# Local attention: the second half of an item's scores behind head mixing and token shift, and the residual sum ahead of the maxima

## The diff under test

On TensorE, the scores of item p - 1 are cut in four parts. The mask and the parts 0 and 1 stay where the scores were, behind the weighing of the values; the parts 2 and 3, with the semaphore that announces the scores, come behind head mixing and token shift of item p - 2 and ahead of the down product. The weighing of the values is written in four parts too, but called one after the other, so its order stays. On VectorE, the residual sum (`add_attention`) comes ahead of the maxima.

```diff
--- before.py
+++ after.py
@@ -1070,10 +1070,10 @@
                 squared_length(p, 1)
                 seed(p)
                 cosines(p, 1)
+            if exists(p - 2):
+                add_attention(p - 2)
             if exists(p - 1):
                 maximum(p - 1)
-            if exists(p - 2):
-                add_attention(p - 2)
             if exists(p):
                 sines(p, 1)
             if exists(p - 2):
@@ -1107,26 +1107,29 @@
                                            rq[:, i % 2, x, c * P:(c + 1) * P], C.ident[:, :])
             last.then_inc(*PE(i, "qkT", x))
 
-        def scores(i):
+        def scores_mask(i):
             t = i % NT
             eng.wait_ge(*A.at(i, "kT"))
             for b in range(2):
                 nc.tensor.matmul(C.bank(SCORES + b), C.ident_bf[:, :],
                                  mask[:, int(t > 0), :].unsqueeze(1).to_broadcast([P, 4, P]), start=True, stop=True)
-            for s in range(4):
-                for w in range(W):
-                    for half in range(W):
-                        for j in range(2):
-                            for r in range(2):
-                                b = r ^ half
-                                c = s + 4 * b if W == 2 else s
-                                row, at = 64 * half + WIN * j, (2 * w + j) * WIN
-                                last = nc.tensor.matmul(
-                                    ps[row:row + WIN, SCORES + b, s * P + w * SPAN:s * P + (w + 1) * SPAN],
-                                    qT[r * E:(r + 1) * E, c, at:at + WIN],
-                                    kT[r * E:(r + 1) * E, c, t * P + at:t * P + at + SPAN],
-                                    start=False, stop=True, skip_group_check=True)
-            last.then_inc(*PE(i, "S"))
+
+        def scores(i, s):
+            t = i % NT
+            for w in range(W):
+                for half in range(W):
+                    for j in range(2):
+                        for r in range(2):
+                            b = r ^ half
+                            c = s + 4 * b if W == 2 else s
+                            row, at = 64 * half + WIN * j, (2 * w + j) * WIN
+                            last = nc.tensor.matmul(
+                                ps[row:row + WIN, SCORES + b, s * P + w * SPAN:s * P + (w + 1) * SPAN],
+                                qT[r * E:(r + 1) * E, c, at:at + WIN],
+                                kT[r * E:(r + 1) * E, c, t * P + at:t * P + at + SPAN],
+                                start=False, stop=True, skip_group_check=True)
+            if s == 3:
+                last.then_inc(*PE(i, "S"))
 
         def turn_probs(i):
             eng.wait_ge(*G.at(i, "probs"))
@@ -1135,10 +1138,11 @@
                                            pr[:, h * P:(h + 1) * P], C.ident[:, :])
             last.then_inc(*PE(i, "pT"))
 
-        def weigh_values(i):
-            eng.wait_ge(*A.at(i, "pT"))
-            eng.wait_ge(moved[i % 2], moved_by[i])
-            for c in range(CH):
+        def weigh_values(i, part):
+            if part == 0:
+                eng.wait_ge(*A.at(i, "pT"))
+                eng.wait_ge(moved[i % 2], moved_by[i])
+            for c in range(part * CH // 4, (part + 1) * CH // 4):
                 for j in range(2):
                     for w in range(W):
                         for r in range(2):
@@ -1148,7 +1152,8 @@
                             last = nc.tensor.matmul(ps[r * E:(r + 1) * E, O + w, c * n + WIN * j:c * n + WIN * (j + 1)],
                                                     v[:, (2 * c + r) * E:(2 * c + r + 1) * E],
                                                     pT[keys, slab, row:row + WIN], start=True, stop=True)
-            last.then_inc(*PE(i, "O"))
+            if part == 3:
+                last.then_inc(*PE(i, "O"))
 
         def mix_heads(i):
             wo = layers[i // NT]["wo"]
@@ -1222,16 +1227,22 @@
                     eng.wait_ge(*A.at(0, "exp"))
                 turn_unit(p - 1, 1)
             if exists(p - 2):
-                weigh_values(p - 2)
+                for part in range(4):
+                    weigh_values(p - 2, part)
             if exists(p - 1):
                 if p == 1:
                     eng.wait_ge(filled, FILLED)
-                scores(p - 1)
+                scores_mask(p - 1)
+                scores(p - 1, 0)
+                scores(p - 1, 1)
             if exists(p - 2):
                 mix_heads(p - 2)
                 if p < ITEMS:
                     eng.wait_ge(*V.at(p, "sin", 0))
                 shift_tokens(p - 2)
+            if exists(p - 1):
+                scores(p - 1, 2)
+                scores(p - 1, 3)
             if exists(p - 3):
                 if p > ITEMS:
                     eng.wait_ge(*V.at(p - 4, "y"))
```

## What the kernel has to compute

```python
q, k, v = split(h @ wqkv)                     # heads of 64
q, k = rotary(l2norm(q) * qs, l2norm(k) * ksc)
sim = einsum('bhwid,bhwjd->bhwij', bq * 8, bk2)   # a window sees itself and the one before
attn = softmax(where(mask, -max, sim))
o = einsum('bhwij,bhwjd->bhwid', attn, bv2)
x = x + o @ wo
h = layernorm(shift_token(x))
a, g = split(h @ w1 + b1)
x = x + (a * gelu(g)) @ w2 + b2
```

## The kernel as it stood

| | |
|---|---|
| median of 3 runs | 1178.58 us (1174.35 to 1193.57) |
| the profiled execution | 1182.58 us, span 1180.8 us |
| spans of the 8 cores | 1160.0 to 1180.8 us |
| mean granted TensorE clock | 0.866 (slowest core) to 0.903 |
| TensorE busy | 934.5 us, 79% |
| VectorE busy | 802.3 us, 68% |
| ScalarE busy | 608.9 us, 52% |
| GpSimd busy | 594.2 us, 50% |

### One profiled run, no edit

One profiled execution on the slowest core, in us unless ns is written; L12 is line 12 of the kernel. 1 busy time (PEld: TensorE's weight loads), 2 busy tenths in 40 slices (PEclk: granted clock), 3 DMA queues, 4 the chain that ended last, 5 costly groups with the idle time before them and its releaser, 6 DMA issues. The chain is left out here.

```text
span 1180.8 us, 27532 instructions; the slowest of 8 cores (1160.0 to 1180.8 us)
## 1 busy us (share of the span) xinstructions
PE 934.5 (79%) x11457; PEld 747.6 (63%) x11457; DVE 802.3 (68%) x1639; ACT 608.9 (52%) x1376; POOL 594.2 (50%) x644
## 2 busy tenths in 40 slices
PE   6897668999888888887996699679878866867643
PEld 4675456878777777776776556556756645546532
DVE  3665566887688678776782454568834687588766
ACT  2542356777677667766675166358853511221131
POOL 2342276676677676766672045367721424476000
PEclk8898777888899889989997799869988987979875
DMA  7000011021211212122101300001024000000000
GB/s 248 2 1 1 1 49 56 20 69 38 87 38 54 72 37 85 41 72 58 30 24 60 121 25 1 1 14 25 19 79 176 1 0 1 1 1 1 1 0 9
DMA packets 12765, 47.79 MB, mean 40 GB/s; under 512 B 1696, under 2 KB 2720, under 8 KB 11744
## 3 DMA queue, kind: packets, MB, share of 16 engines
q1 hardware_dynamic: 12640, 46.02, 12.4%
HBM read 32.12 MB, written 0.26 MB: 27 GB/s over the span
## 5 line engine op out<-in xcount | busy, mean ns | idle before, releaser
L800 POOL TENSOR_TENSOR l0ffn_rotated<-l0ffn_rotated,l0ffn_r 128x1024 f32<-128x1024 f32 x48 | 113.7, 2369 | 54.1 <-DVE l0ffn_r L979 54.1
L1099 PE MATMUL ps<-l0ffn_wqkv_upper,l0ffn_hT 128*128 128x512 f32 x288 | 105.2, 449 | 20.8 <-DVE l0ffn_r L979 10.8
L806 POOL TENSOR_TENSOR l0ffn_rotated<-l0ffn_rotated,l0ffn_rn 128x1024 f32<-128x1024 f32 x48 | 106.1, 2210 | 3.3
L888 ACT ACTIVATE l0ffn_pr<-ps,l0ffn_negmax 128x64 f32<-128x64 f32 x384 | 81.0, 361 | 40.7 <-DVE l0ffn_negmax L1000 40.7
L1099 PEld LDWEIGHTS ps<-l0ffn_wqkv_upper,l0ffn_hT 128*128 128x128 f32 x288 | 54.6, 210 | 31.8 <-DVE l0ffn_r L979 11.7
L1124 PE MATMUL ps<-l0ffn_kT,l0ffn_qT 64*32 64x64 f32 x3072 | 43.2, 238 | 35.1 <-issue 35.1
L1159 PE MATMUL ps<-weights,l0ffn_aoT 128*128 128x128 f32 x384 | 62.4, 328 | 6.3 <-ACT l0ffn_aoT L899 4.8
L1124 PEld LDWEIGHTS ps<-l0ffn_kT,l0ffn_qT 64*32 64x32 f32 x3072 | 35.5, 111 | 49.5 <-issue 49.4
L311 PE MATMUL ps<-ones,ident 128*128 128x128 f32 x288 | 46.7, 339 | 24.6 <-DVE bn_st L258 24.6
L1159 PEld LDWEIGHTS ps<-weights,l0ffn_aoT 128*128 128x128 f32 x384 | 57.0, 235 | 9.5 <-issue 6.2
L971 DVE TENSOR_TENSOR l0ffn_rotated<-ps,l0ffn_tables_scaled 128x1024 f32<-128x1024 f32 x48 | 58.4, 1218 | 6.3 <-ACT l0ffn_squares L872 5.3
(11 more groups left out here) (478 smaller groups left out, 2820.2 us busy)
## 6 DMA issues: line engine op xcount, KB each, us to landing
l0ffn_values_shifted<-l0ffn_values SPq DMA_DIRECT2D x24, 384.0 KB, 3.5
weights<-in_l0ffn_mlp SPq DMA_DIRECT2D x6, 537.0 KB, 7.1
weights<-in_l0ffn_q SPq DMA_DIRECT2D x6, 512.0 KB, 5.2
weights<-in_l0ffn_k SPq DMA_DIRECT2D x6, 512.0 KB, 5.3
weights<-in_l0ffn_v SPq DMA_DIRECT2D x6, 512.0 KB, 5.2
weights<-in_l0ffn_out SPq DMA_DIRECT2D x6, 512.0 KB, 6.5
l0ffn_values_shifted<-l0ffn_values SPq DMA_DIRECT2D x18, 128.0 KB, 3.6
weights<-in_l2ffn SPq DMA_DIRECT2D x1, 2288.0 KB, 9.4
```

The lines of the kernel that those rows point to most:

```text
L800: nc.gpsimd.tensor_tensor(rq[:, i % 2, x], rq[:, i % 2, x], r2[:, x], ALU.add).then_inc(*G(i, "rot", x))
L806: nc.gpsimd.tensor_tensor(v, v, rn[:, i % 2, x].unsqueeze(2).to_broadcast([P, H, E]), ALU.mult).then_inc(*G(i, "unit", x))
L888: last = nc.scalar.activation(pr[:, g * SPAN:(g + 1) * SPAN], s[:, g * SPAN:(g + 1) * SPAN], ACT.Exp, bias=nm[:, i % 2, g:g + 1])
L1099: last = nc.tensor.matmul(C.bank((Q, K, VALUES)[x] + hf), hT[:, part, at:at + P], w[:, col:col + 512], start=(k == 0), stop=(k == 2))
```

## Timing with the edit

The edit cost 6.3% of the run time.

The changed kernel takes 1252.28 us (median; 1250.38 to 1255.12) against 1180.74 us for the kernel before: a ratio of 1.0627, with a 95% interval of 1.0572 to 1.0682. The forecast was 1214 us, with 1240 us as the upper end of its range; the time lies above it. The ratios leave out executions that a disturbed chip lengthened: one of the kernel before (without it the medians differ by 73.7 us, not 71.5), three of the four with the sines first and two of the five with only the residual sum put first, which are read by the rest.

A forecast was written before the change was run, and what follows sets the result against it. TensorE was taken to set the pace of both local stages. Late scores cost 53 us, filled gaps give back 17 us, the second stage costs 16 us: +52 us, discounted to +36 us, so 1214 us, range 1180 to 1240 us.

The forecast's parts named there:

- Which way it goes: Whole kernel: no work removed, scores end later; slower by over 2% given chance 0.65, within 2% 0.25, faster 0.10.
- Both chains move alike: First local stage: last projection starts about 2.2 us later per period; exponents, gating the next gate product, move as much.
- The gaps at the score matmuls: First-stage score matmuls: idle for "issue" of 35.1 us over 24 items; half may be filled, giving 17 us.
- A burst without a gap leaves head mixing less often at a low clock: First local stage, TensorE: side gain named beside the 17 us for gaps, with no size of its own.
- Head mixing itself starts 0.9 us earlier: First stage, TensorE: half the scores (43.2 us over 24 items) moves behind head mixing, which starts 0.9 us earlier.
- the sum: Both local stages: 53 us for 24 items, less 17 us for gaps, plus 16 us for 8 items: +52 us.
- The 3.15 us: First stage, end of head mixing until the sines are done: together 4.65 us instead of 1.5 us.
- 0.7 for the gaps: First-stage score matmuls, per period: the share of the 17 us expected back from "issue" gaps over 24 items.
- I take a third off for the clock and for waits that later work absorbs: Whole kernel: discount on the summed loss, bringing +52 us down to +36 us.
- The price of 2 us per item in the second stage: Second local stage: maxima 1.23 us and sines 0.75 us shift alike; about 2 us, 16 us for 8 items.

## Afterwards

### Why the forecast had the direction right and the size wrong

The forecast was 36 us more than the kernel before; measured were 71.5 us more.

**The main cause.** In the changed kernel the scores of an item end only after head mixing and the token shift, and everything that hangs on their maxima comes later by as much: on VectorE the second sines, which the period's last projection needs, and on ScalarE the exponents and the copies behind them, which the next period's gate product needs. Counted from the start of head mixing, both come about 3 us later (2.82 and 3.02 us in items at full clock). Taking both chains off the changed kernel (sines ahead of the maxima, exponents in two instructions) brought it from 1252.28 to 1203.24 us, while the same two edits left the kernel before at 1181.88 us. So 49 of the 71.5 us are shown to be these two chains. Not all of that is standing still: in the mean of the eight cores the first stage grew by 63.5 us, of which TensorE's busy time was 29.3 us, for the same matmuls at a lower granted clock (0.901 where it was 0.924). With both chains shortened the busy time there fell again from 537.5 to 519.0 us and the clock rose to 0.922, so the longer matmuls come for a good part with the waits.

**Which way it goes: right.** It was argued that no work goes away and that the maxima move out from under head mixing in front of work that TensorE waits for. TensorE's wait for the sines rose from 4.5 to 40.0 us in the first stage.

**Both chains move alike: right, and more binding than it was put.** Either chain alone hides the other. With the sines first, the time was 1255.75 us; with short exponents alone, 1245.73 us. The trace shows why: in the changed kernel the projection waits 1.65 us for the sines and, 3 us on, the gate product still waits 0.25 us for the copies behind the exponents.

**The gaps at the score matmuls: right.** Half of the 35.1 us of idle for "issue" was expected to go, 17 us; 16.7 us went. Of the 21 gaps of the kernel before, 11 lay in the second half of an item's 128 score matmuls (16.1 us); one of these is left in the changed kernel. The nine that it has in the first half lie at the same matmuls of the same items as before.

**"A burst without a gap leaves head mixing less often at a low clock": wrong.** Before, head mixing ran below 0.75 of the full clock in 4 to 8 of 24 items, depending on the core; in the changed kernel in 10 to 14. Fewer gaps lay ahead of it, but on the slowest core seven of the 14 such items now followed a wait of about 2 us for the copy that head mixing reads.

**"Head mixing itself starts 0.9 us earlier": mis-sized.** Head mixing needs a copy by ScalarE of what the values' matmuls wrote. The whole scores had covered that copy; half of them did not in 11 of 24 items (before, 5). TensorE's wait for it grew from 4.8 to 17.9 us on the slowest cores, 0.55 us per item, and ate up more than half of the 0.9 us. That wait was not in the sum. The 3.15 us by which the last projection was to move away from the end of head mixing were about right, and a little high: the sines had been done 0.3 us before TensorE reached the projection anyway.

Over the same 19 periods of all eight cores a period grew by 2.70 us in the mean, where 1.55 us had been forecast before the discount (3.15 less 0.9 less 0.7 for the gaps). From the end of head mixing to the last projection it was 2.84 us more (forecast 3.15). From the start of the scores to head mixing it was 0.91 us less, where the shorter scores and the filled gaps were to give 1.6 us: the idle right ahead of head mixing, most of it for the copy, grew by 0.62 us, which is nearly all of the difference. Head mixing took 0.29 us longer, and the stretch from the last projection to the next scores 0.47 us longer; both stood at nothing in the forecast.

Where a weight load was late, ScalarE stood still ahead of the copy, as these rows of the changed kernel's timeline show:

```profile
386.14 1.06 ACT L860 ACTIVATE l0ffn_wqkv_upper<-weights 128x1024 fp32r<-128x1024 f32 x1 [2.38 <-DMA weights<-in_l0ffn_v]
...
387.11 1.01 ACT L899 ACTIVATE l0ffn_aoT<-ps 128x1024 f32<-128x1024 f32 x1
...
388.17 3.58 PE L1164 MATMUL ps<-weights,l0ffn_aoT 128*128 128x128 f32 x16 [2.17 <-ACT l0ffn_aoT L899]
```

ScalarE waited 2.38 us for the weights, copied them for 1.06 us, and only then made head mixing's copy (L899), for which TensorE idled 2.17 us; the 16 matmuls then took 3.58 us where they took 2.05 us in the item at full clock.

**"I take a third off for the clock and for waits that later work absorbs": wrong, and the step that failed most.** The sum was +52 us before this discount and +36 us after it; measured was +71.5 us, so the discount alone is 16 of the 35.5 us that were missing. The clock went the other way and added to the loss: in the first stage it fell from 0.924 to 0.901 and TensorE's busy time rose by 29.3 us, as said above. Nor did later work absorb the waits: the last projection moved by 2.84 us and the period grew by 2.70 us. The price of 2 us per item in the second stage was a little high: seven periods grew by 10.4 us, 1.5 us each.

**Which part of the change does it.** With the kernel before and only the residual sum put ahead of the maxima, the time was already 1218.65 us, some 40 us more: the maxima then wait for head mixing though their scores are ready. With the second half of the scores directly behind head mixing and ahead of the shift, the changed kernel took 1215.1 us; 1.32 us less from head mixing to the maxima gave back 37 us over 32 items, 1.16 us each. The two reorderings can't be parted the other way: with the shift ahead of the second half and the maxima ahead of the residual sum, shift, residual sum, maxima and scores would each wait for the next, so that was not tried.

**What stays open.** The kernel with both chains shortened is still 22 us above the kernel before. On its slowest core TensorE waits 16.1 us for head mixing's copy, where it was 4.8 us before, and 12.8 us for the normalized tokens that VectorE makes behind the maxima (L1179, 1.9 us before); against that stand 16.0 us at "issue" instead of 35.1 us. That these waits, with the slower matmuls, are the rest is argued from the trace and was not isolated by a run. Nor did a run hold the clock still, so how much of the longer busy time is the clock's alone is not shown.

### What to carry to other kernels

When an engine's work is cut and its later half moved back, price the move by the instruction that announces the result, and follow every consumer behind it on every engine until the bottleneck engine waits again; here two consumers came back to TensorE, and mending one alone gained next to nothing. Look too at what the moved work used to cover, as a copy under it becomes a wait. And where the bottleneck engine has no slack, don't discount a sum of new waits on it: here the waits brought a lower clock and longer matmuls with them. Compare all cores before judging the clock, as the slowest core of one profile can be the one with an unusual clock.

### What the runs showed of the hardware

TensorE stood still for "issue" within long runs of tiny matmuls, once in nearly every item (21 times, 35.1 us, the longest 4.5 us), though no semaphore held it. From one item to the next the gap moved on by 39 of the 128 matmuls (64 to 103, 16 to 55, 55 to 94), that is 78 instructions with the weight loads, as a boundary at a fixed number of instructions would. In the profile's records, 506, 762 or about 1270 TensorE instructions lie between one gap and the next, each a little below two, three or five times 256. The Trainium skill, "Runtime: NRT & Kernel Launch", section "Instruction fetch mechanics", says that an engine's instructions are refilled in blocks of 16 KiB (256 instructions) while it executes and that the cost is mostly hidden; the spacing of the gaps agrees with the blocks, the 35.1 us do not agree with the cost being hidden. With slow work between the halves of the scores the gaps came down to 10 in number and 18.4 us. No run took the fetching itself away, so that it is the cause is not shown.

The same 16 matmuls of head mixing took 2.05 us after an idle of 0.81 us in one item of the changed kernel and 3.58 us after one of 2.17 us in another; the granted clock of the two stretches, in the view by windows (length, busy us of PE, PEld, DVE, ACT and POOL with instruction counts, granted clock, DMA share, GB/s), is 1.00 and 0.55:

```profile
437.00:440.00 3.00, 2.45 (x20) 2.29 (x20) 0.51 (x2) 0.91 (x2) 2.46 (x7) 1.00 0.00 0
...
388.00:391.80 3.80, 3.58 (x16) 3.38 (x16) 0.02 (x1) 1.60 (x3) 2.43 (x3) 0.55 0.00 0
```

0.55 is close to the lower of the two levels, 1.2 of 2.4 GHz. On that core head mixing had waited 1.98 to 2.38 us for its copy in seven items, and in all seven its clock was 0.50 to 0.71; a wait on this engine can so cost more than its own length. An idle of that size does not always do it: in the kernel before, a gap of 2.71 us within the scores was followed by 73 more score matmuls and then by head mixing in 2.05 us, at a clock of 1.00.

Over 22 periods of the first stage the granted clock of the slowest core was 0.89 before and 0.92 after, which looks as if the clock had risen. The other cores say otherwise: in the kernel before six of the eight had 0.95 to 0.98 there, in the changed kernel none more than 0.93.
